# Four equal row blocks, with an order of the mask columns for each block

### Which function is being tuned?

```python
h = relu(layernorm(x))
scores = (h @ W @ a1)[:, None] + (entity @ W @ a2)[None, :]
e = where(adj > 0, leaky_relu(scores, 0.2), -9e15)
x = x + elu(softmax(e, axis=1) @ entity + h)
h = relu(layernorm(x))
x = x + (adj == 1) @ h + h
```

### What does the change do?

The blocks become four of two halves. Every block takes the 512-column groups of the masks in an order of its own (`COLUMNS`), and the host lays the chunks out in that order. The pieces run in a new order; twelve of them (`DIRECT`) read their masks from the ring, where a chunk lies before its shift is put in, and `put_shift` waits for those pieces. 18 pieces run among the steps, 14 behind them. The sums of `entity`, the columns `s_cols` and two small loads move to other places ahead of the first step, and the code for blocks of one half goes.

```diff
-HALVES = (1, 1, 2, 2, 2)
+HALVES = (2, 2, 2, 2)
...
+COLUMNS = ((0, 1, 2, 3, 4, 5, 6, 7), (2, 3, 4, 5, 6, 7, 0, 1), (4, 5, 6, 7, 0, 1, 2, 3), (6, 7, 0, 1, 2, 3, 4, 5))
...
-ORDER = ((0, 0), (0, 1), (1, 0), (1, 1), (2, 0), (2, 1), (3, 0), (3, 1),
-         (0, 2), (0, 3), (1, 2), (1, 3), (2, 2), (2, 3), (3, 2), (3, 3), (0, 4), (0, 5),
-         (1, 4), (1, 5), (2, 4), (2, 5), (3, 4), (3, 5),
+COLUMNS = ((0, 1, 2, 3, 4, 5, 6, 7), (2, 3, 4, 5, 6, 7, 0, 1), (4, 5, 6, 7, 0, 1, 2, 3), (6, 7, 0, 1, 2, 3, 4, 5))
+ORDER = ((1, 0), (1, 1), (0, 0), (0, 1), (2, 0), (2, 1), (2, 2), (2, 3), (3, 0), (3, 1), (3, 2), (3, 3),
+         (0, 2), (0, 3), (3, 4), (3, 5), (1, 2), (1, 3),
+         (0, 4), (0, 5), (1, 4), (1, 5), (2, 4), (2, 5),
          (0, 6), (0, 7), (1, 6), (1, 7), (2, 6), (2, 7), (3, 6), (3, 7))
-PIECE_AT = (78, 82, 87, 91, 96, 100, 105, 109, 114, 118, 122, 126, 130, 134, 138, 142, 146, 150, 154)
+PIECE_AT = (47, 51, 57, 61, 67, 71, 79, 83, 88, 92, 96, 100, 104, 108, 112, 116, 120, 124)
 PIECES = len(PIECE_AT)
-VISITS = (1, 3, 5, 7)
-OPENS = (0, 2, 4, 6, 8, 10, 12, 14)
-PART_AT = (116, 120, 150)
+DIRECT = (0, 1, 4, 5, 6, 7, 8, 9, 10, 11, 14, 15)
+LOADED = tuple(v for v in range(len(ORDER)) if v not in DIRECT)
+VISITS = (1, 3, 7)
+OPENS = (0, 2, 4, 8, 12, 16, 22)
+PART_AT = (91, 95, 123)
 EDGES = 4
-RINGED = 16
+RINGED = 6
+LOAD_AT = (28, 34, 56, 62, 70, 74)
...
+    def tile_at(b, jt):
+        return COLUMNS[b][jt // SUB] * SUB + jt % SUB
+
+    def place(b, j):
+        return COLUMNS[b].index(j)
+
...
-        n = max(0, int((q - 8) * 2.2) - 3) if q < 32 else 0
+        n = max(0, int((q - 16) * 1.2)) if q < 32 else 0
...
-    SROWS = [(8,), (14, 18), (13, 15), (13, 15)]
-    TURN = [max(read_at(b + 1) - b * NT + d, SROWS[b][-1] + 3) for b, d in ((0, 2), (1, 2), (2, 1), (3, 1))]
+    SROWS = [(8, 10), (13, 15), (13, 15)]
+    TURN = [max(read_at(b + 1) - b * NT + 1, SROWS[b][-1] + 3) for b in range(NB - 1)]
     LARGEST = [t + 2 for t in TURN]
     SHIFTS = [t + 3 for t in TURN]
-    VROWS = [SHIFTS[0] + 2, SHIFTS[1] + 1, SHIFTS[2] + 1, SHIFTS[3] + 1]
...
+        def chunks_of(p, j):
+            q = chunk0[p] + 2 * place(p, j)
+            return q, q + 1
...
+        def masks(v, i, s):
+            if v in DIRECT:
+                at = i % 2 * 2 * HALF + s * HALF
+                return am[:, chunks_of(*ORDER[v])[i // 2] % RING, at:at + HALF]
+            return edges(v)[:, i, s * HALF:(s + 1) * HALF]
...
+            for q in range(16, RING):
+                load(q)
...
+                for w in DIRECT:
+                    if q in chunks_of(*ORDER[w]):
+                        dve.wait_ge(piece_done, w + 1)
...
+                    if v in DIRECT:
+                        for q in chunks_of(p, j):
+                            pe.wait_ge(landed[q % RING], 16 * (q // RING + 1))
+                    else:
+                        pe.wait_ge(edges_in[v], 16)
...
-                                      edges(v)[:, i, s * HALF:(s + 1) * HALF],
+                                      masks(v, i, s),
...
+            deviation(0)
+            deviation(1)
+            pe.wait_ge(gtab_ready, 1)
             pe.wait_ge(ld_ent, 16)
             w = 4 * (D + 1)
             for k in range(NT // 4):
-                mm = t.matmul(pa[:, 1, 0:w], onesf[:], enta[:, 4 * k:4 * k + 4].rearrange("p t d -> p (t d)"),
+                mm = t.matmul(turned[:, 0:w], onesf[:], enta[:, 4 * k:4 * k + 4].rearrange("p t d -> p (t d)"),
                               start=(k == 0), stop=(k == NT // 4 - 1))
             mm.then_inc(esum_ps, 1)
-            deviation(0)
-            pe.wait_ge(gtab_ready, 1)
-            for k in range(3):
+            biggest(0, 0)
+            deviation(2)
+            biggest(0, 1)
+            deviation(3)
+            biggest(0, 2)
+            s_rows(0, 0)
+            s_rows(0, 1)
+            biggest(0, 3)
+            s_cols()
+            for k in range(4, NQ):
                 biggest(0, k)
-            deviation(1)
-            s_rows(0, 0)
-            pe.wait_ge(h0_ready, 1)
-            s_cols((0,), pb[:, 0])
-            biggest(0, 3)
-            biggest(0, 4)
-            deviation(2)
-            biggest(0, 5)
-            biggest(0, 6)
-            deviation(3)
-            biggest(0, 7)
-            turn(0, 0)
-            v_rows(0, 0)
-            pe.wait_ge(h0_ready, NP)
-            s_cols(range(1, NP), pb[:, 3])
+            for h in range(2):
+                turn(0, h)
+            for h in range(2):
+                v_rows(0, h)
...
-                if HALVES[b] == 1:
-                    t.matmul(acc(first[b])[0:D + 1, :], enta[:, jt], yp[:, n % YS, 0:HALF],
-                             start=(jt == 0), stop=(jt == NT - 1)).then_inc(pv_done, 1)
-                else:
-                    if jt == 0 and b >= 3:
-                        pe.wait_ge(num_sb, first[b - 1] if b >= 4 else first[2])
-                    for s in range(2):
-                        t.matmul(acc2(b)[s * D:(s + 1) * D, :], enta[:, jt, 0:D], yp[:, n % YS, s * HALF:(s + 1) * HALF],
-                                 start=(jt == 0), stop=(jt == NT - 1), tile_position=(0, s * D))
+                if jt == 0 and b >= 2:
+                    pe.wait_ge(num_sb, first[b - 1])
+                for s in range(2):
+                    t.matmul(acc2(b)[s * D:(s + 1) * D, :], enta[:, tile_at(b, jt), 0:D],
+                             yp[:, n % YS, s * HALF:(s + 1) * HALF],
+                             start=(jt == 0), stop=(jt == NT - 1), tile_position=(0, s * D))
...
-    for m in HALVES:
+    for m, order in zip(HALVES, COLUMNS):
         t = 4 // m
-        a = np.asarray(adj)[r:r + m * HALF].reshape(m * HALF, NT // t, t, P).transpose(1, 3, 2, 0)
+        a = np.asarray(adj)[r:r + m * HALF].reshape(m * HALF, M // HALF, HALF)[:, list(order)]
+        a = a.reshape(m * HALF, NT // t, t, P).transpose(1, 3, 2, 0)
```

More of the change, by code:

```diff
@@ L98, in read_at @@
         return sum_at(b, NQ - 1) + 1
-    SROWS = [(8,), (14, 18), (13, 15), (13, 15)]
-    TURN = [max(read_at(b + 1) - b * NT + d, SROWS[b][-1] + 3) for b, d in ((0, 2), (1, 2), (2, 1), (3, 1))]
+    SROWS = [(8, 10), (13, 15), (13, 15)]
+    TURN = [max(read_at(b + 1) - b * NT + 1, SROWS[b][-1] + 3) for b in range(NB - 1)]
     LARGEST = [t + 2 for t in TURN]
     SHIFTS = [t + 3 for t in TURN]
-    VROWS = [SHIFTS[0] + 2, SHIFTS[1] + 1, SHIFTS[2] + 1, SHIFTS[3] + 1]
-    FIN = [dict(den=1, inv=2, bc=3, t=5, e=6, c=8, xc=9, sq=10, var=11, vs=12, h=15, hi=16, r=18, mid=19, lo=21)]
-    FIN += [dict(den=1, inv=2, bc=3, t=4, e=4, c=6, xc=7, sq=7, var=8, vs=9, h=11, hi=11, r=12, mid=12, lo=14)
-            ] * (NB - 2)
+    VROWS = [t + 1 for t in SHIFTS]
+    FIN = [dict(den=1, inv=2, bc=3, t=4, e=4, c=6, xc=7, sq=7, var=8, vs=9, h=11, hi=11, r=12, mid=12, lo=14)
+           ] * (NB - 1)
     LONE_AT = 6
@@ L127, in graph_layers @@
         edge = sb("edge", [P, EDGES, 2 * CHUNK], FP8)
-        part = sb("part", [P, NP, HALF], F32)
+        part = sb("part", [P, len(VISITS), HALF], F32)
         yp = sb("yp", [P, YS, 2 * HALF], F32)
@@ L192, in graph_layers, with ring_chunk @@
         arep = am[0:D, 22].bitcast(F32)[:, 0:P]
-        def ring_chunk(v):
-            return NC - RING + v - RINGED
+        def chunks_of(p, j):
+            q = chunk0[p] + 2 * place(p, j)
+            return q, q + 1
+        def ring_chunk(u):
+            return NC - RING + u - RINGED
         def edges(v):
-            if v < RINGED:
-                flat = edge[:, v % EDGES]
+            u = LOADED.index(v)
+            if u < RINGED:
+                flat = edge[:, u % EDGES]
             else:
-                flat = am[:, ring_chunk(v) % RING].bitcast(FP8)
+                flat = am[:, ring_chunk(u) % RING].bitcast(FP8)
             return flat.rearrange("p (t i) -> p t i", t=4)
+        def masks(v, i, s):
[3 more added lines that the diff above has]
+            return edges(v)[:, i, s * HALF:(s + 1) * HALF]
         pa = ps("pa", [P, 4, HALF])
@@ L224, in gather @@
             p = ORDER[v][0]
-            return pb[:, 3] if v <= VISITS[-1] else (pb[:, 3], pa[:, 0], pa[:, 1], pb[:, 1])[p]
+            return pb[:, 3] if v <= VISITS[-1] else (pa[:, 0], pa[:, 1], pb[:, 2], pb[:, 3])[p]
         def bank_s(b, i):
@@ L237, in graph_layers @@
         landed = [sem(f"landed{k}") for k in range(RING)]
-        edges_in = [sem(f"edges_in{v}") for v in range(len(ORDER))]
+        edges_in = {v: sem(f"edges_in{v}") for v in LOADED}
         out_done = sem("out_done")
         consts = sem("consts")
-        zeroed = sem("zeroed")
         eyeb_ready = sem("eyeb_ready")
@@ L326, in own_at @@
         def own_at(v):
-            return PIECE_AT[v] - 2
+            return PIECE_AT[v] - 3
         block = ctx.enter_context(nc.Block())
@@ L332, in _ @@
         def _(sp):
+            sp.dma_start(wt_sb[:], w_t).then_inc(ld_w, 16)
+            sp.dma_start(a_sb[:], a_cols).then_inc(ld_w, 16)
```

(131 more changed lines are left out.)

9 lines of the change are left out of this document (removed).

### Where does the old version spend its time?

How to read it: one execution, slowest core, us unless ns; L and a number is a source line. 1 busy time by engine, 2 the same in 40 slices (tenths; PEclk the granted TensorE clock), 3 DMA queues, 4 the chain that set the end, 5 groups by cost and what they waited for, 6 DMA issues and landing times. The chain is left out here.

```text
span 417.6 us, 5471 instructions
## 1 busy us (share of the span) xinstructions
PE 370.3 (89%) x2181; PEld 133.0 (32%) x2181; DVE 318.8 (76%) x382; ACT 194.5 (47%) x247; POOL 133.3 (32%) x190
## 2 busy tenths in 40 slices
PE   1795898898987689899979999998789999999896
PEld 1562522222321113233312233323222433334464
DVE  2653768999799998988979787999797899844211
ACT  1400345565645556654456556534465564642100
POOL 7698410111312217621112151045070737000500
PEclk9979599999999999999999999999999999999999
DMA  8999999676635999999998999955569999999511
GB/s 274 213 213 214 213 213 212 116 123 100 102 56 97 154 157 149 167 119 157 182 152 126 148 141 132 136 50 52 50 54 106 108 107 107 105 108 107 61 52 50
DMA packets 25385, 54.14 MB, mean 130 GB/s; under 512 B 1872, under 2 KB 10128, under 8 KB 25104
## 3 DMA queue, kind: packets, MB, share of 16 engines
q0 software_dynamic: 24192, 50.34, 85.6%
q1 hardware_dynamic: 1008, 3.42, 2.2%
q10 hardware_dynamic: 160, 0.03, 0.0%
HBM read 136.63 MB, written 1.05 MB: 330 GB/s over the span
## 5 line engine op out<-in xcount | busy, mean ns | idle before, releaser
L584 ACT ACTIVATE yp<-yp,tbias 128x1024 f32<-128x1024 f32 (+1 forms) x160 | 154.3, 977 | 127.3 <-DVE yp L804 126.0
L804 DVE SCALAR_TENSOR_TENSOR yp<-s8b,t8neg,am 128x1024 f32<-128x1024 f32 (+1 forms) x160 | 168.1, 1076 | 24.7 <-PE pb L1081 16.2
L1068 PE MATMUL pb<-yp,enta 128*64 128x512 f32 x384 | 102.5, 616 | 16.7 <-ACT yp L584 16.6
L359 POOL DMA_DIRECT2D am<-adj_t x64 | 35.3, 557 | 144.5 <-DVE yp L804 144.5
L717 DVE TENSOR_TENSOR am<-am,vx 128x2048 uint16<-128x2048 uint16 x64 | 79.5, 1243 | 0.7 <-ACT vx L505 0.7
L1062 PE MATMUL pb<-yp,enta 128*65 128x512 f32 x128 | 64.0, 619 | 7.6 <-ACT yp L584 7.5
L1081 PE MATMUL pb<-yp,onesf 128*32 128x512 f32 x384 | 51.1, 605 | 0.0
L1068 PEld LDWEIGHTS pb<-yp,enta 128*64 128x64 f32 x384 | 21.3, 136 | 69.3 <-ACT yp L584 42.0
L991 PE MATMUL pb<-edge,h 128*64 128x512 fp8e4 x288 | 39.9, 384 | 0.0
L1062 PEld LDWEIGHTS pb<-yp,enta 128*65 128x65 f32 x128 | 15.1, 139 | 41.8 <-ACT yp L584 25.0
L991 PEld LDWEIGHTS pb<-edge,h 128*64 128x64 bf16 x288 | 17.0, 111 | 34.5 <-issue 29.8
(11 more groups left out here) (156 smaller groups left out, 314.1 us busy)
## 6 DMA issues: line engine op xcount, KB each, us to landing
am<-adj_t POOLq DMA_DIRECT2D x76, 512.0 KB, 10.2
edge<-adj_t POOLq DMA_DIRECT2D x12, 512.0 KB, 9.3
edge<-adj_t POOLq DMA_DIRECT2D x8, 256.0 KB, 7.2
am<-adj_t POOLq DMA_DIRECT2D x8, 256.0 KB, 22.2
enta<-ent SPq DMA_DIRECT2D x1, 1040.0 KB, 5.0
xs<-xt SPq DMA_DIRECT2D x1, 1024.0 KB, 8.1
out<-yp SPq DMA_DIRECT2D x4, 256.0 KB, 2.0
mats<-eye SPq DMA_DIRECT2D x1, 256.0 KB, 5.4
```

The costliest lines, as they stand in the source:

```text
L359: pool.dma_start(am[:, q % RING], adj_t[q]).then_inc(landed[q % RING], 16)
L584: sc.activation(y, y, ACT.Exp, bias=tbias[:, jt:jt + 1]).then_inc(exp_done, 1)
L804: v.scalar_tensor_tensor(out=yp[:, n % YS, 0:W], in0=s8b[:, b % 2, 0:W], scalar=t8neg[:, jt:jt + 1], in1=am[:, (chunk0[b] + c) % RING, jt ...
L1068: t.matmul(acc2(b)[s * D:(s + 1) * D, :], enta[:, jt, 0:D], yp[:, n % YS, s * HALF:(s + 1) * HALF], start=(jt == 0), stop=(jt == NT - 1), ...
```

### How long did it take before?

| | before |
|---|---|
| time, median of 3 runs | 421.19 us (420.09 to 422.22) |
| the profiled execution: time, span | 419.45 us, 417.6 us |
| TensorE busy, mean granted clock | 370.3 us (89%), 0.971 |
| VectorE, ScalarE, GpSimd busy | 318.8, 194.5, 133.3 us |
| TensorE in 64 half-width steps (L1062) | 64.0 us |
| TensorE in 96 full-width steps (L1068, L1081) | 102.5 and 51.1 us |
| chunks of masks; loads of masks for pieces | 64; 12 of 512 KB into `edge`, 8 of 256 KB into `edge`, 12 of 512 KB and 8 of 256 KB into the ring |

### What was expected?

The prediction took TensorE and VectorE to be near their limits from the first block to the end; minus 8 us at the next block's start and minus 1 to 2 behind it gave about 411 us, between 405 and 418.

### What happened to the run time?

Change in run time: -1.1%.

| | before | after |
|---|---|---|
| time, median | 421.71 us (420.09 to 422.36, 4 runs) | 416.42 us (415.42 to 416.64, 4 runs) |
| the profiled execution: time, span | 419.45, 417.6 us | 416.58, 414.8 us |
| TensorE busy, mean granted clock | 370.3 us, 0.971 | 360.7 us, 0.947 |
| VectorE busy | 318.8 us | 306.9 us |
| moved by transfers | 54.14 MB | 47.85 MB |

After stands to before as 0.9885, with a 95% interval from 0.9863 to 0.9907: faster by 1.15%. The two profiled executions lie only 2.9 us apart where the medians lie 5.3 apart, because the profiled execution of before was shorter than its other runs. The granted clock is TensorE's clock as a share of full speed; 0.50 is the lower of its two levels, called half clock here.

The account below looks back on a forecast made before the run.

Parts of the forecast that it names:

- The mechanism: Ahead of the first full-width block before: 32 full-width steps replace 64 half-width, 66 us instead of 90; first step 15 later.
- the first step was reckoned at 61 us: Ahead of the first block: last of 16 chunks lands at about 48 us, plus 2 and 11; 15 later.
- the first block was reckoned at 66 us: First block: 32 x 1.25 + 16 x 1.2, about 60 us of VectorE, plus about 6 for the next block's sums.
- the start of the next block: Full-width block behind the first: begins at about 128 instead of 136 us, minus 8.
- The 11 us: From the last matmuls of the sums to the first step: 8 us before, put at 11 at full width.
- the landing: Ahead of the first block: 16 chunks, 8.39 MB at about 213 GB/s, the last landing at about 48 us.
- The failing step: Ahead of the first step: 48 us for the last chunk, 2 for landing, then directly the 11 us.
- the way to a slower kernel: First sums late, TensorE at half clock, first block starts near 70 us, new waits for pieces: 424 us; slower 0.08.
- A piece that moves to the tail: Behind the first block: 18 pieces instead of 19; about 2.7 us moves to the tail, filling TensorE's 2.07 us idle.
- The relief of the transfers: Stretch with pieces: twelve mask loads go away, but TensorE bounds it; 1 or 2 us gained.

### Why was the prediction right in direction and too large in size?

The change was forecast to bring the time down to 411 us, with 405 to 418 as the range; it came down to 416.42 us, 5.3 us where about 10 were forecast. The mechanism was right, fewer and wider steps against a later start. Two terms of the sum failed, both ahead of the second block: the first step was reckoned at 61 us and began at 64.3, and the first block was reckoned at 66 us and took 69.5. These terms put the start of the next block at 127 us (the forecast wrote about 128); in the trace it was 133.85, against 135.85 before.

**The main cause of the gain: half-width steps went.** 64 steps of 512 rows had taken 90.2 us in the profile, 32 steps of 1024 rows took 69.5. A half-width step cost VectorE 745 ns and a full one about 1290, and one block's finish and one reading of sums fall away: VectorE was busy for 77.7 us of the 90.2 and is for 63.4 of the 69.5. The other 6 of the 20.6 us are waits: VectorE had idled 8.0 us ahead of its half-width steps, 7.6 of them for TensorE, which was busy for 81.8 us in these two blocks and is for 60.1 in the one that replaces them. Of the 20.6 us, 18.6 went to the later first step. That the gain does not come from the masks read in the ring was shown by undoing that second part alone: with every piece loading its masks again, 6.3 MB more, the kernel took 416.69 us, against 416.42 us with the change and about 421 before. That it comes from the blocks is read from the two traces; the blocks alone were not put back.

**The cost was named and sized too small.** The forecast said that the first block must wait for 16 chunks instead of 8, let the last of them land at 48 us with 2 us on top, and added 11 us from the last sums to the first step: 61 us, 15 us later than the 45.7 of before. In the profile after the change it began at 64.3, 18.6 us later. The 11 us were right (10.7 measured), and so was the landing: the 8.39 MB had been moved between 49 and 50 us (8.26 and 8.47 MB by then). The failing step was to let the sums end when the chunks had landed, at 50 us: they ended at 53.6. The engines' chain ahead of them was left out of the sum. All the matmuls of the columns `s_cols` now run ahead of the last sums, 5.0 us in this profile; x arrives later (first used at 13.9 us, 9.9 before; two small loads put in front of it in its queue are part of the reason, for without them it was used at 12.4); and TensorE runs part of this at half clock. So it came to the last sums late and waited for no chunk. In two other profiles with the same opening the columns took 3.7 us, TensorE waited about 1 us for the last chunk, and the first step came at 62.7 and 63.1 us. With the two loads put back alone the kernel took 414.55 us, with the first step at 62.5 us and TensorE waiting 2.0 us for the last chunk; when the first block's sums were in addition made not to wait for the second eight chunks, the first step still began only at 59.95 us (412.23 us in one run, of a kernel that leaves out half of these sums). So chunks allowed about 62.5 us and the engines' chain 60 to 64, and both had to be sized.

**The first block was sized by busy time.** The forecast gave it 66 us, the sum of VectorE's work without a wait. VectorE was busy for 63.4 us of it; but it took 69.5, with 3.4 us of waits for TensorE and 2.2 us for the next block's shift from ScalarE.

**The half clock was given as the way to a slower kernel.** It did come, with 0.58 granted from 67 to 72 us. Keeping TensorE busy up to the first step, with 42 extra matmuls, brought 1.00, a block of 68.6 us and a kernel of 414.05 us. This agrees with what the Trainium skill says in "TensorE: Matmul & The Clock Gate", under "What's actually happening": the lower clock is the default and activity releases it. The half clock is a cost of 1 to 2 us, not one that turns the sign.

**Behind the first block the forecast was nearly right.** A piece that moves to the tail was to fill the idle time before the last `h`; the tail grew by 0.5 us, with one piece of 2.7 us more, and that wait of 2.07 us is gone. The relief of the transfers was put at 1 to 2 us; the run with all masks loaded again, slower by 0.3 us by the medians and 0.7 by the ratios to before, shows no gain that stands out of the spread. By the profiles the three full blocks and the tail together gained 0.8 us.

Left open: by the medians the gain is 5.3 us, and the two traces place 2.8 of them, since the traced execution of before was shorter than its other runs. Part of this goes with TensorE's clock: of 20 later runs of the kernel before, the 12 with a mean granted clock of 0.971 or 0.972 took 420.4 us in the mean and the 8 with 0.967 or 0.968 took 421.6, and the traced one had 0.971.

### What carries over to other kernels?

When a first stage is made larger so that it runs at a better rate, its rate is only half of the sum: all that it must wait for grows too. Reckon that start along each path separately, transfers and engines, and take the later; when the two lie close together, here within 2 to 3 us, mending one gives no more than the difference. A stage's length is its busy time and its waits at both ends, so add those of the nearest stage already in the profile.

Before counting on saved transfers, look in the trace for an engine that waits for one: here 12 loads fewer bought at most what the spread hides, although the transfers had been near 100% busy in two of the three stretches with pieces.

### What did the runs show of the hardware?

Loads issued from GpSimd hold up its other work. In the run with all masks loaded and the loads badly ordered, 12 issues in a row took 8.46 us, and the power function of a block's finish behind them came so late that VectorE waited 6.8 us; the kernel took 422.94 us, and 416.69 with the same loads spread. The Trainium skill says the like in "DMA: Bandwidth & Descriptors", under "SWDGE vs HWDGE vs iDMA": the descriptors of a transfer issued from GpSimd are computed by code on that engine. The trace agrees as far as it can: each such issue of 512 KB kept GpSimd for 0.71 us.

Waits of 1.9 and 2.4 us ahead of the first steps, with 26 extra matmuls in between, still left TensorE at 0.50 from 67 to 72 us; with 42, and the waits nearly filled, it was granted 1.00 from 54 us to the end of the first block.
